# Graph sums three tiles ahead, in three pieces between queries and scores; neighbour mean and quotient at the end of VectorE's iteration

## What was changed

The graph sum of a tile is made one iteration earlier: iteration i sums for tile i + 3 (`m`), where it summed for i + 2. It comes in three pieces (its first group, its second, the rest) at three places of TensorE's body, each gathered by GpSimd between other steps. The bank of the sums is now 7 alone (with denominators and projection), and hidden products, output and transposed weights are in bank 5; the degree column moves to bank 6 beside the norms. VectorE makes mean and quotient of tile i + 3 behind the one-hot matrices of tile i, adds up tile i + 2 ahead of the pairing, and applies the weights behind the third head's sort instead of the fourth's. The prologue sums three tiles where it summed two. Some loads at the start are cut in two or reordered, one ScalarE copy at the start is new, and the last expert weight's matmuls are narrower.

```diff
@@ TensorE
-            def gathered_sum(m):
-                (waits; opens bank 7 and the degree column; Fori(0, groups); closes both)
+            def open_columns():
+                nc.tensor.matmul(ps[:, 6, 488:512], zero16[0:1, 0:E], zero16[0:1, 0:24], start=True, stop=False,
+                                 skip_group_check=True)
+            def add_group(k):
+                pe.wait_ge(onehots_ready, k + 1)
+                for u in range(GC):
+                    pe.wait_ge(rows_loaded[u], k * 16 + 16)
+                    (the same matmuls, degree in bank 6)
+            def sum_first(m):
                 pe.wait_ge(mean_out, m + 1)
                 pe.wait_ge(agg_out, m + 1)
                 pe.wait_ge(proj_out, m + 1)
                 nc.tensor.matmul(ps[:, 7, :], zero16[0:1, 0:E], zero16[0:1, :], start=True, stop=False)
+                add_group(before)
+            def sum_second(m):
+                add_group(before + 1)
+            def sum_rest(m):
+                with pe.Fori(2, groups) as n:
+                    add_group(before + n)
+                (closes both)
             def denominators(m):
                 pe.wait_ge(q_loaded, m * 16 + 16)
+                pe.wait_ge(agg_out, m + 2)
...
-            def body(n, cur, p, n2):
+            def body(n, cur, p, m):
                 transpose_queries(n, 0)
                 queries(n, 2)
                 scores(n, 0)
-                if cur is not None:
-                    pe.wait_ge(nvar_ready, n)
                 if p is not None:
                     pe.wait_ge(G_ready, p + 2)
+                open_columns()
+                if m is not None:
+                    sum_first(m)
                 query_norms(n, 0)
                 transpose_queries(n, 1)
-                if n2 is not None:
-                    pe.wait_ge(agg_out, n2 + 2)
                 if p is not None:
                     output(p)
                 queries(n, 3)
                 scores(n, 1)
                 query_norms(n, 1)
+                if m is not None:
+                    sum_second(m)
                 transpose_queries(n, 2)
-                if n2 is not None:
-                    project(n2)
                 inner(n, cur, p)
                 scores(n, 2)
                 query_norms(n, 2)
+                if m is not None:
+                    sum_rest(m)
                 transpose_queries(n, 3)
                 scores(n, 3)
+                if m is not None:
+                    denominators(m)
                 query_norms(n, 3)
...
-            def iteration(i, p, n, n2, n3):
+            def iteration(i, p, n, n2, m, m2):
+                pe.wait_ge(nvar_ready, i + 1)
                 if p is not None:
-                    pe.wait_ge(nvar_ready, i + 1)
                     expert_weights(p)
                 if n2 is not None:
-                    if p is None:
-                        pe.wait_ge(gelu_ready, 1)
-                    else:
-                        pe.wait_ge(G_ready, p + 2)
-                    gathered_sum(n2)
-                    denominators(n2)
+                    project(n2)
                 if n is not None:
-                    body(n, i, p, n2)
+                    body(n, i, p, m)
@@ GpSimd, iteration
-                if n2 is not None:
-                    gather_rest(n2)
...
                 if n is not None:
                     squares(n, 0)
                     stats(n, 2)
+                if m is not None:
+                    gather_second(m)
+                if n is not None:
                     squares(n, 1)
-                if p is not None:
-                    index_sums(i)
-                if n is not None:
                     stats(n, 3)
                 if n2 is not None:
                     inverse_deviation(n2)
+                if p is not None:
+                    index_sums(i)
+                if m is not None:
+                    gather_rest(m)
                 if n is not None:
                     squares(n, 2)
                     squares(n, 3)
                     inverse_norms(n)
-                if n3 is not None:
-                    gather_first(n3)
+                if m2 is not None:
+                    gather_first(m2)
@@ VectorE
             def iteration
-                if n2 is not None:
-                    onehots(n2)
+                if m is not None:
+                    onehots(m)
                 for h in range(1, H):
                     if p is not None:
                         sort_scores(i, h)
-                    if p is not None and h == 4:
+                    if p is not None and h == 3:
                         apply_weights(p)
-                    if n2 is not None and h == 5:
-                        add_neighbours(n2, need, done)
-                        attend(n2, need, done)
-                pair_and_weigh(i, n, n2)
+                if n2 is not None:
+                    if p is not None:
+                        dve.wait_ge(out_ps, p + 1)
+                    sum_up(n2, need, done)
+                pair_and_weigh(i, n, n2, m)
@@ VectorE, end of pair_and_weigh, behind the one-hot matrices
                 last.then_inc(onehot3, 1)
+                if ahead is not None:
+                    add_neighbours(ahead, need, done)
+                    attend(ahead, need, done)
@@ ScalarE, scores (hidden activation ahead of the third scores; sums out behind the last affine)
                 if p is not None:
-                    spread_codes(cur, 2)
-                    spread_codes(cur, 3)
-                if n2 is not None:
-                    projection_out(n2)
+                    for q in range(4):
+                        spread_codes(cur, q)
+                activate(n, p)
                 scores_out(n, 2, cur)
-                affine(n, 3)
-                activate(n, p)
                 if p is not None:
                     exponentials(cur)
+                affine(n, 3)
+                if m is not None:
+                    sums_out(m)
                 scores_out(n, 3, cur)
+                if m is not None:
+                    denominators_out(m)
@@ TensorE, prologue
-                gathered_sum(0), denominators(0), project(0), gathered_sum(1), denominators(1)
+                for m in range(3):
+                    open_columns()
+                    sum_first(m)
+                    sum_second(m)
+                    sum_rest(m)
+                    denominators(m)
+                    (waits)
+                    if m < 2:
+                        project(m)
```

More of the change, by code:

```diff
@@ L175, in build @@
         norms = ps[0:T, 6, 496:512]
+        degree = ps[0:T, 6, 488:489]
         scores_seen, sums_open, kv_closed, gelu_open, bq_split, Wq_centered, ssq_ready = map(
@@ L226, in iterations @@
             prologue()
[L227 to L232, removed]
+            iteration(0, None, 1, 2, 3, 4)
+            with eng.Fori(1, NT - 4) as i:
+                iteration(i, i - 1, i + 1, i + 2, i + 3, i + 4)
+            iteration(NT - 4, NT - 5, NT - 3, NT - 2, NT - 1, None)
+            iteration(NT - 3, NT - 4, NT - 2, NT - 1, None, None)
+            iteration(NT - 2, NT - 3, NT - 1, None, None, None)
+            iteration(NT - 1, NT - 2, None, None, None, None)
         block = ctx.enter_context(nc.Block())
@@ L240, in _ @@
                 sp.sem_inc(counter, 1)
-            sp.dma_start(xs[:, 0, :], x[0:T, :]).then_inc(x0_loaded, 16)
-            sp.dma_start(dst_f, dst_rows.rearrange("c (h t) -> c h t", h=2)).then_inc(edges_loaded, 16)
+            for a, b in ((0, 112), (112, T)):
+                sp.dma_start(xs[a:b, 0, :], x[a:b, :]).then_inc(x0_loaded, 16)
             for g in range(2):
                 sp.dma_start(wbig[:, g, :, :], w_first[:, g, :, :]).then_inc(first_loaded[g], 16)
-            sp.dma_start(xs[:, 1, :], x[T:2 * T, :]).then_inc(x1_loaded, 16)
+            for a, b in ((0, 112), (112, T)):
+                sp.dma_start(xs[a:b, 1, :], x[T + a:T + b, :]).then_inc(x1_loaded, 16)
             for g in range(2, 5):
                 sp.dma_start(wbig[:, g, :, :], w_first[:, g, :, :]).then_inc(first_loaded[g], 16)
+            sp.dma_start(dst_f, dst_rows.rearrange("c (h t) -> c h t", h=2)).then_inc(edges_loaded, 16)
             sp.dma_start(xs[:, 2:NT, :], x[2 * T:N, :].rearrange("(t p) d -> p t d", p=T)).then_inc(x_loaded, 16)
@@ L377, in gather_first, with gather_second @@
                 gather_group(before, first, 0)
+            def gather_second(m):
+                first, groups, before = bounds_of(m)
+                gather_group(before + 1, first + GC, 1)
             def gather_rest(m):
                 first, groups, before = bounds_of(m)
-                gather_group(before + 1, first + GC, 1)
                 with pool.Fori(2, groups) as n:
@@ L421, in prologue @@
             def prologue():
[L422 to L428, removed]
+                for m in range(3):
+                    gather_first(m)
+                    gather_second(m)
```

(98 more changed lines are left out.)

58 lines of the change are left out of this document (26 added, 32 removed).

## The computation

```python
xn = _layernorm(x)                      # x: 1250 x 512; src, dst: 21250 edges, sorted by dst
# graph layer
h = layer_norm(xn) * gamma + beta
summed = segment_sum(h[src], dst)       # per node, the sum over its edges
cnt = segment_sum(ones, dst)
mean = summed / maximum(cnt, 1.0)
gnn = relu(mean @ W_l.T + b_l + h @ W_r.T) + xn
# linear attention, 16 heads: q, k relu'd
mix = (q @ (k^T v) / (q @ sum(k) + 1e-15)) @ proj.T + proj_b
x = x + gnn + mix
# product-key experts
q = layer_norm(layer_norm(x) @ Wq.T + bq)          # 8 heads of 2 x 128
s0, s1 = l2norm(q0) @ l2norm(keys0).T, l2norm(q1) @ l2norm(keys1).T
top 16 of each, top 16 of their pair sums -> fs, fi
w = softmax(fs)
out = sum over h, k of gelu(y . down[fi]) * w * up[fi]
x = x + out
```

## Where the time went without the edit

| | |
|---|---|
| median of 3 runs | 1333.48 us |
| profiled execution, its own time | 1331.33 us |
| its span | 1329.6 us, 16260 instructions |
| granted TensorE clock, mean | 0.81 |
| PE busy | 978.3 us (74%), 4692 instructions |
| PEld busy | 601.6 us (45%) |
| DVE busy | 799.1 us (60%), 2684 instructions |
| ACT busy | 318.9 us (24%) |
| POOL busy | 411.0 us (31%) |
| chain that ended last, by engine | PE 36%, DVE 24%, issue 17%, DMA 8%, ACT 6%, POOL 5% |

### Its profile

How to read it: one execution, slowest core, us unless ns; L and a number is a source line. 1 busy time by engine, 2 the same in 40 slices (tenths; PEclk the granted TensorE clock), 3 DMA queues, 4 the chain that set the end, 5 groups by cost and what they waited for, 6 DMA issues and landing times.

```text
span 1329.6 us, 16260 instructions
## 1 busy us (share of the span) xinstructions
PE 978.3 (74%) x4692; PEld 601.6 (45%) x4723; DVE 799.1 (60%) x2684; ACT 318.9 (24%) x627; POOL 411.0 (31%) x482
## 2 busy tenths in 40 slices
PE   3899999445596786875895884974974974979525
PEld 1466566112262562552571571561552652557404
DVE  2533331236291691992892893793794794689992
ACT  1111211000141420430530530530520420434220
POOL 3121120344215343343343253253153253232100
PEclk9899999677787867977966967977977977878566
DMA  6511111854204024124024024123113213100000
GB/s 216 150 68 62 51 61 65 306 184 147 94 1 143 24 72 142 32 72 142 31 72 142 31 72 139 34 72 121 52 58 115 72 44 119 60 1 8 1 8 8
DMA packets 29903, 109.41 MB, mean 82 GB/s; under 512 B 3956, under 2 KB 7400, under 8 KB 28432
## 3 DMA queue, kind: packets, MB, share of 16 engines
q0 software_dynamic: 14400, 70.79, 16.6%
q1 hardware_dynamic: 14491, 37.18, 8.6%
q10 hardware_dynamic: 948, 0.79, 0.2%
HBM read 94.65 MB, written 14.08 MB: 82 GB/s over the span
## 4 chain that ended last, share of the span: by engine, by line
PE 36%; DVE 24%; issue 17%; DMA 8%; ACT 6%; POOL 5%; DVEq 2%; POOLq 1%; SPq 0%; ACTq 0%
PE ps L1093 9%; DMA arena<-planes,islot 7%; PE ps L1184 6%; PE ps L1211 5%; DVE arena L901 3%; DVE side L900 3%; DVE side L896 3%; DVE side L905 3%; POOL arena L371 2%; PE ps L1246 2%; PE ps L1118 2%; ACT arena L569 2%; DVE side L908 2%; PE ps L1311 2%; PE ps L1255 2%
## 5 line engine op out<-in xcount | busy, mean ns | idle before, releaser
L371 POOL DMA_INDIRECT arena<-planes,islot x180 | 196.6, 1092 | 179.8 <-PE ps L1184 123.2
L1184 PE MATMUL ps<-arena 128*128 128x512 bf16 x510 | 171.5, 474 | 5.1 <-issue 4.5
L1211 PE MATMUL ps<-wbig,xnT 128*125 128x512 f32 x320 | 157.2, 637 | 4.7 <-ACT xnT L522 4.7
L1303 PE MATMUL ps<-arena 128*128 128x16 f16 x1260 | 118.5, 243 | 27.0 <-issue 19.3
L826 DVE TENSOR_SCALAR cnt<-arena 125x1 f32<-125x1 f32 x10 | 1.5, 153 | 221.9 <-ACT arena L512 221.9
L1303 PEld LDWEIGHTS ps<-arena 128*128 128x128 f16 x1260 | 118.1, 232 | 32.1 <-issue 23.9
L1181 PE MATMUL ps<-onesb,arena 128*128 128x1 bf16 x180 | 33.3, 185 | 107.4 <-DMA arena<-planes,islot 94.5
L1181 PEld LDWEIGHTS ps<-onesb,arena 128*128 x180 | 19.4, 108 | 184.7 <-issue 182.0
L1246 PE MATMUL ps<-knT,side 128*125 128x256 f32 x320 | 92.1, 439 | 13.2 <-ACT side L543 13.2
L1211 PEld LDWEIGHTS ps<-wbig,xnT 128*125 128x125 f32 x320 | 63.3, 204 | 80.5 <-issue 76.8
L510 ACT ACTIVATE arena<-ps 125x512 f32<-125x512 f32 x10 | 6.0, 597 | 359.2 <-PE ps L1188 359.2
(11 more groups left out here) (217 smaller groups left out, 1750.2 us busy)
## 6 DMA issues: line engine op xcount, KB each, us to landing
wbig<-in_w_first SPq DMA_DIRECT2D x5, 1024.0 KB, 19.2
wbig<-in_w_ffn SPq DMA_DIRECT2D x5, 1024.0 KB, 13.5
planes<-arena SPq DMA_DIRECT2D x10, 375.0 KB
arena<-planes,islot POOLq DMA_INDIRECT x180, 4.5
R_kept<-arena SPq DMA_DIRECT2D x10, 250.0 KB
x_kept<-arena SPq DMA_DIRECT2D x10, 250.0 KB
q_kept<-arena SPq DMA_DIRECT2D x10, 250.0 KB
arena<-q_kept SPq DMA_DIRECT2D x10, 250.0 KB, 2.7
```

Of the source, the lines that this page charges most:

```text
L371: nc.gpsimd.indirect_dma_start(rows[:, u, :], None, planes[:, :], bass.IndirectOffsetOnAxis(ap=islot[:, s, u:u + 1], axis=0)).then_inc(row ...
L1184: last = nc.tensor.matmul(ps[:, 7, :], d_ap, rows[:, u, D * j:D * j + D], start=False, stop=False, skip_group_check=True)
L1211: nc.tensor.matmul(ps[0:T, j % 2, :], yT[:, k, :], WqT[:, j, k, :], start=(k == 0), stop=False)
L1303: last = nc.tensor.matmul(ps[:, 5 + q // 32, 16 * (q % 32):16 * (q % 32) + 16], Lh_flat[:, q::64], Hh[:, part, :, :, q].rearrange("p q a - ...
```

## Measured

The kernel now needs 10.2% less time.

The changed kernel took 1196.34 us, the median of 4 runs (1193.93 to 1200.11), against 1332.53 us for the kernel before, the median of 4: ratio 0.8982, 95% interval 0.8951 to 0.9013. The profiled execution spans 1192.1 us against 1329.6 us, 137.5 us less. Busy time moved far less: TensorE 944.4 us for 978.3, VectorE 780.3 for 799.1, GpSimd 404.8 for 411.0. What went is mostly waiting.

The account below looks back on a forecast made before the run. Neither TensorE nor VectorE bounds alone; they wait for each other in turn, with the whole graph sum on the chain. Savings of 115 and 23 us, 17 back: 1333 - 121 = 1212, said as 1222 us, range 1188 to 1270.

Parts of the forecast that it names:

- cutting the sum in pieces: TensorE's body: the same 18.5 us of graph sum work spread over the body; faster by over 0.3% given 0.92.
- a gather's issue and landing run beside queries and scores: GpSimd's gathers, waited for on the chain from 703.7 to 733.3 us, would overlap TensorE's queries and scores.
- VectorE has nothing to wait for inside its sorts: VectorE at L826: its idle of 26.8 us for the graph sum's result would go.
- 85 us forecast: Loop iteration: 101.5 us before, falling to 80 to 90 us, likeliest 85, with VectorE's own chain close beside it.
- mean and quotient move to where TensorE has the expert weights to do: VectorE: 6.6 us of work, with the reciprocal of 3.3 us, placed beside TensorE's expert weights.
- A few us where a piece waits for its gather: TensorE's body: a few us of waiting, counted with about 26 us of body and 20 us of sums.
- the slower case that the prediction named: GpSimd holds the squares behind unfree pieces, TensorE runs at the lower clock: iteration stays 101.5 us, about 1345 us; slower 0.05.
- the prologue's third sum: Prologue: a third tile summed, 30 us partly hidden by the centring of the weights, 17 us back.
- the eighth iteration's missing one: Eighth iteration: loses its graph sum altogether and saves about 23 us.
- seven iterations at 16.5 us each: Seven iterations with a sum: each saves about 16.5 us, 115 us together.
- two chains catching on each other: TensorE's and VectorE's nearly equal chains would catch on each other, raising the total from 1212 to 1222 us.
- The fear of more time at the lower clock: Part of the slower case: TensorE runs at the lower clock, 0.64 to 0.75 in two of the stretches before.

## Afterwards

### Why the prediction came out right, and what it mis-sized

The forecast was 1222 us, 1188 to 1270, with 0.92 on faster; 1196 us was measured. Its range held, and cutting the sum in pieces is the main cause, as it said. It had the two effects of that together, and the one that it put first is the smaller; several terms of its sum were off, and a cost that it did not have kept the time inside the range.

**The main cause.** In the kernel before, the graph sum stood on TensorE in one piece, 29.7 us an iteration, between VectorE's weights and the next tile's queries, and two of its three gathers were waited for there, as a group's rows have no second buffer. The prediction gave two effects of cutting it up: a gather's issue and landing run beside queries and scores, and VectorE has nothing to wait for inside its sorts. Both came, and both hang on the pieces. With the sum put back in one piece, still three tiles ahead, the kernel took 1295.8 us, and its loop took 101.5 us an iteration again, for 88.8 in the changed kernel: of the 136 us gained, 99.5 us go with the pieces alone. Most of the rest is the eighth iteration, which has no sum any more (66.0 us in that kernel too, for 101.3).

**The gathers are the smaller part.** The prediction's account begins with the gathers and prices the two effects together. With the gathers left out of both kernels (1193.4 and 1083.9 us) the change still gained 109 us of its 136; counted from the first tile's body on, 108.5 us for 153.9 with them. So 45 us are gathers that are now hidden. The larger part is the order of the work: the first piece holds 6 of a tile's 18 chunks and takes TensorE 6.9 us, and the other 12 chunks are done where VectorE does not wait for what stands behind them. That this order is what brings those 108.5 us is argued from the waits below and from the run in one piece; the sum in one piece without gathers was not run.

**VectorE's wait.** It waited 26.8 us an iteration for the sum before, and 14.1 us with the gathers left out. Working one tile further ahead did not remove this by itself: with the sum in one piece VectorE waited 20.2 us for the experts' output, which TensorE makes behind the sum. Only with the pieces is there no such wait. All of the change but the pieces, a tile further ahead and the moved steps of VectorE and ScalarE together, brought 6.5 and 8.1 us in the two intervals where VectorE's loop does not turn, and nothing in the loop.

**The loop iteration: 85 us forecast, 88.8 measured.** The step that failed is "mean and quotient move to where TensorE has the expert weights to do", taken as 6.6 us of work and no more. The move also put waits on long instructions directly ahead of the turn of VectorE's loop, where its sequencer, which issues the instructions, goes back to the loop's start. Before, it could go through the turn while the last one-hot matrices (2.3 us and 0.7 us each) still ran, and the idle ahead of the next tile was 0.3 us. In the changed kernel it has first to see the quotient's reciprocal done, nothing long is left to cover the turn, and VectorE idles 9.1 to 9.5 us in every turn, 2 us of it for loads; 7.6 us reach TensorE as a wait for the weights. With VectorE's loop written out the kernel took 1157.5 us and 78.8 us an iteration; with the quotient moved behind the turn, 1169.9 us and 82.0 us. So with its loop written out the interval was just below the 80 to 90 us forecast, and with the turn it was above the likeliest 85. That the range held is in part luck: the turn, which the forecast did not have, cost 38.8 us, and without it the 1157.5 us lie below the range's 1188, as the eighth iteration and the two beside the loop gave more than they were counted for. The Trainium skill, "Runtime: NRT & Kernel Launch", section "Instruction fetch mechanics", says that a taken branch whose target is not in the engine's instruction window stalls until it is fetched; by that rule a long loop body pays at its turn. The trace agrees with a stall at the turn: two stretches of 3.8 and 3.3 us in which the sequencer does nothing, absent where the loop is left, and 7.6 us less idle with the loop written out; that it is the fetch, no run here shows.

**"A few us where a piece waits for its gather".** This term was too small. The gathers still cost 8.8 us of the iteration, for 12.2 before: without them the changed kernel took 1083.9 us, 80.0 us an iteration. GpSimd can issue the last piece only behind the index sums, needs 10.3 us for its six gathers (691.3 to 701.6 us in the trace, the copy of the indices included), and the squares stand behind them; TensorE waits 6.8 us for those. That is the mechanism of the slower case that the prediction named, GpSimd holding the squares behind the pieces. It would have undone the loop's gain at 21.5 us (80.0 us without gathers, 101.5 before), and came to 8.8. Moving the squares ahead of the gathers gave 1204.0 us, no gain: the wait went over to the rows' landing. The 1345 us of that slower case is not what its own terms give: 1333 us and 17 for the prologue's third sum, less 23 for the eighth iteration's missing one, is 1327.

**The term by term sum.** The forecast took seven iterations at 16.5 us each, 115 us. Measured between VectorE's copies of the transposed codes, one a tile: 29.6 us in the first (the first copy comes 13.2 us earlier although the first body starts 16.4 us later, 375.4 for 359.0), 20.4 in the second, 12.7, 12.7, 12.4 and 13.0 in the four with a turn, 22.6 in the last, 123 us together. The 29.6 us are in part the clock: from the start of the first body to the first copy it was granted at 0.96 for 0.80, and TensorE was busy 76.6 us for 92.2. The eighth, without a sum: 23 us forecast, 34.4 measured (101.3 to 66.9). It also loses one-hot matrices and quotient on VectorE, 9.3 us, which would about make the difference; no run took these apart. The prologue's third sum: 17 us back forecast, 16.4 measured. The drain is 3.9 us longer, which was not foreseen and stays open. 123 + 34.4 - 16.4 - 3.9 is the 137.5 us of the two spans. The 10 us that the forecast then added for two chains catching on each other were not needed: the two intervals beside the loop took 80.7 and 79.1 us, below the 85 us counted.

**The clock.** The fear of more time at the lower clock did not come true: it is granted at 0.85 and 0.79 in the two stretches of an iteration, 0.847 over the execution for 0.81 before. TensorE's busy time fell by 34 us with the same matmuls but for a handful (4726 weight loads for 4723; 30 of the sum's 540 matmul records are missing from the trace before). What is left of the lower level: after TensorE's 8 us wait for the weights the first two chunks of a sum take 1.30 us each for their three matmuls, the third 0.95, and 0.67 us from then on.

### What to carry to other kernels

Where a multi-buffered transfer cannot be had, cut the consumer in as many pieces as there are transfers and set work of at least a round trip between them. Making it one step earlier without cutting it left the loop's interval where it was, because the engine that had waited for the long piece now waited for what stood behind it. The pair of kernels without gathers suggests that cutting a long piece pays without any transfer in it too, where another engine waits for what comes after. Take the transfers out of both kernels before calling them the cause. In a loop on any engine, look at what stands last: a wait for a long instruction's end there exposes the whole turn, so end the body with long instructions that nothing in the body waits for, or write the loop out. Compare the iterations in the loop with those written out beside it; if they differ with the same work, the turn is on the path.

### What the runs showed of the hardware

The turn of VectorE's loop over one tile's body left 9.1 to 9.5 us of idle where nothing covered it. Its sequencer did nothing for 3.8 and 3.3 us of that (3.6 and 3.2 us at the next turn), once behind the loop's branch and once at the opening of the inner loop; 2 us remained without the turn (the loads of bounds and the address arithmetic). In the kernel before, where one-hot matrices covered it, the idle was 0.3 us.

GpSimd's issue of one gather takes 0.95 us as a rule, but 1.98 and 1.76 us in the last piece, while VectorE ran its 3200-element int16 comparisons:

```profile
696.94 1.82 DVE L969 TENSOR_TENSOR arena<-arena,side 125x3200 int16<-125x3200 int16 x1
699.00 1.83 DVE L969 TENSOR_TENSOR arena<-arena,side 125x3200 int16<-125x3200 int16 x1 [0.24 <-ACT arena L583]
```

The first piece's first issue takes 2.76 us in each of six iterations. It starts while VectorE multiplies one-hot matrices, and ends 0.95 us after that instruction's end, here at 725.93 us:

```profile
724.11 2.76 POOL L375 DMA_INDIRECT arena<-planes,islot  x1 [0.94 <-POOL islot L370]
723.64 2.29 DVE L1009 TENSOR_TENSOR arena<-side,arena 128x4096 f16<-128x4096 f16 x1
```

Beside VectorE's scans for the largest scores (MAX8) 31 issues took 0.94 to 1.11 us. The Trainium skill, "SBUF — State Buffer", section "SBUF: two separate sides", describes a port pair that VectorE and GpSimd share and of which one, a VectorE instruction with two inputs in SBUF among them, holds the other off for a whole instruction. The trace agrees in the direction for the comparisons, about 1 us more for each of two issues, and for the multiplication the issue ends, to 0.02 us in all six, one issue's length after it; no run here took either away, so it stays a coincidence in time.
